# Three-layer perceptron: SP's wait in the turns of three-tile pieces, split into a wait for the check and a shorter wait for TensorE

## What was changed

In rounds 1 to 4 SP waited, before the load of slot s, for TensorE to have finished `(s + 1) * T + LEAD + 1` tiles of the ring's previous turn. Now it waits for one tile less, and first for `x_checked` to have passed the slot's three tiles. So that both waits use one count, `x_checked` starts LEAD (1) higher: ScalarE's warm-up activation adds LEAD to it, and the other two waits on it ask for LEAD more. The loads and the computation are the same.

```diff
             def free_of_early(e, n):
-                sp.wait_ge(x_checked, early * RING - RING + -(-(e + n) // T) * T)
+                sp.wait_ge(x_checked, early * RING - RING + -(-(e + n) // T) * T + LEAD)
                 sp.wait_ge(tiles_summed[halves - 1], early * RING - RING + (e + n + LEAD))
+
+            def free_of_group(r, s):
+                count = r * RING + ((s + 1) * T + LEAD - RING)
+                sp.wait_ge(x_checked, count)
+                sp.wait_ge(tiles_summed[halves - 1], count)
...
             with sp.Fori(1, early) as r:
                 for s in range(slots):
-                    free(r, s * T, T, T)
+                    free_of_group(r, s)
                     load(r, s)
...
-            dve.wait_ge(x_checked, rounds * RING)
+            dve.wait_ge(x_checked, rounds * RING + LEAD)
...
-            nc.scalar.activation(table_warm[:], zeros[:, 0:1], ACT.Relu)
+            nc.scalar.activation(table_warm[:], zeros[:, 0:1], ACT.Relu).then_inc(x_checked, LEAD)
```

## The computation

```python
# r_x (512, 12288), W1 (256, 12288), W2 (32, 256), Wout (1, 32)
h1 = jax.nn.relu(jnp.dot(x, W1.T) + b1)
h2 = jax.nn.relu(jnp.dot(h1, W2.T) + b2)
out = jnp.dot(h2, Wout.T) + bout
```

## The kernel as it stood

| what | before |
|---|---|
| median of 3 runs | 101.93 us (101.9 to 104.17) |
| profiled execution, its own time | 101.53 us |
| its span in the trace | 99.7 us |
| TensorE matmuls busy | 95.5 us, 96% |
| VectorE busy | 70.6 us, 71% |
| ScalarE busy | 78.7 us, 79% |
| bytes moved | 37.81 MB, mean 379 GB/s |
| DMA queue q1, share of 16 engines | 91.8% |
| chain that ended last, by engine | PE 90%, DMA 5%, DVE 1%, ACT 1% |
| 1152 KB load, issue to landing (median) | 5.5 us |
| 768 KB load, issue to landing (median) | 6.2 us |

### One profiled run, no edit

The page is one execution under the profiler, slowest core; times in us unless marked ns, Lnnn a source line. Parts: engine busy times, 40 slices in busy tenths (PEclk is TensorE's granted clock), DMA queues, the critical chain, the costliest instruction groups (busy, mean ns, idle before and its releaser), DMA issues.

```text
span 99.7 us, 1482 instructions
## 1 busy us (share of the span) xinstructions
PE 95.5 (96%) x416; PEld 71.8 (72%) x416; DVE 70.6 (71%) x179; ACT 78.7 (79%) x119; POOL 0.2 (0%) x4
## 2 busy tenths in 40 slices
PE   5989999999999999999999999999999999999971
PEld 1338788777777777777777777888888888777830
DVE  1067777887777777787777779778678778778741
ACT  5068888988888888898888889989889889989820
POOL 0000000000000000000000000000000000000000
PEclk9999999999999999999999999999999999999998
DMA  3999999999999999999999999999999999999000
GB/s 52 371 436 436 429 425 418 421 425 429 433 418 414 421 429 433 421 421 418 418 425 433 421 414 409 424 414 421 419 414 424 412 419 421 412 424 379 5 3 7
DMA packets 5770, 37.81 MB, mean 379 GB/s; under 512 B 772, under 2 KB 776, under 8 KB 3336
## 3 DMA queue, kind: packets, MB, share of 16 engines
q1 hardware_dynamic: 5768, 37.79, 91.8%
HBM read 37.79 MB, written 0.00 MB: 379 GB/s over the span
## 4 chain that ended last, share of the span: by engine, by line
PE 90%; DMA 5%; DVE 1%; ACT 1%; issue 0%; SPq 0%; ACTq 0%
PE h_ps L213 89%; DMA landing<-xw 5%; PE h_ps L224 1%; ACT h L353 1%; DVE x_r L268 0%; SPq L151 0%; PE y_ps L231 0%; DVE h L314 0%; DVE y L318 0%; ACTq L352 0%
## 5 line engine op out<-in xcount | busy, mean ns | idle before, releaser
L213 PE MATMUL h_ps<-x_r,w_lo 128*128 128x512 f32 x192 | 75.7, 394 | 0.3 <-DVE x_r L268 0.3
L213 PE MATMUL h_ps<-x_r,w_hi 128*128 128x512 f32 x192 | 75.3, 392 | 0.0
L268 DVE CAST x_r<-landing 128x512 fp32r<-128x512 f32 x96 | 37.4, 423 | 17.5 <-DMA landing<-xw 10.3
L338 ACT ACTIVATE low_copy<-landing 128x1536 bf16<-128x1536 uint16 (+1 forms) x38 | 48.1, 1265 | 0.0
L213 PEld LDWEIGHTS h_ps<-x_r,w_lo 128*128 128x128 f32 x192 | 36.0, 188 | 14.5 <-DVE x_r L268 3.9
L213 PEld LDWEIGHTS h_ps<-x_r,w_hi 128*128 128x128 f32 x192 | 36.1, 188 | 5.5
L336 ACT ACTIVATE w_hi<-landing 128x768 fp32r<-128x768 f32 (+1 forms) x38 | 28.4, 747 | 12.7 <-DMA landing<-xw 9.5
L271 DVE TENSOR_TENSOR w_lo<-landing,w_hi 128x256 fp32r<-128x256 f32 x76 | 35.8, 490 | 2.4
L338 ACT ACTIVATION_READ_ACCUMULATOR low_copy<-landing x38 | 7.1, 187 | 0.0
L204 PE MATMUL h_ps<-zeros 128*128 128x512 bf16 x10 | 4.5, 631 | 0.0
L296 DVE TENSOR_TENSOR w_lo<-landing,w_hi 128x256 fp32r<-128x256 f32 x1 | 0.4, 424 | 4.6 <-ACT w_hi L357 4.6
(11 more groups left out here) (13 smaller groups left out, 2.1 us busy)
## 6 DMA issues: line engine op xcount, KB each, us to landing
landing<-xw SPq DMA_DIRECT2D x19, 1152.0 KB, 5.5
landing<-late_xw SPq DMA_DIRECT2D x17, 768.0 KB, 6.2
landing<-xw SPq DMA_DIRECT2D x1, 896.0 KB, 4.6
landing<-late_xw SPq DMA_DIRECT2D x1, 640.0 KB, 6.4
landing<-xw SPq DMA_DIRECT2D x1, 384.0 KB, 5.0
held<-consts SPq DMA_DIRECT2D x1, 36.0 KB, 6.2
out<-y SPq DMA_DIRECT2D x1, 2.0 KB
```

Source lines behind the costliest of these rows:

```text
L213: last = nc.tensor.matmul(h1_ps[:, m, :], w[:, at + m * P:at + (m + 1) * P], x, start=False, stop=False, skip_group_check=True)
L268: return nc.vector.tensor_copy(x_of(x_r, e), raw_x(e))
L338: nc.scalar.activation(x_of(low_copy, e, n), low, ACT.Copy, accum_out=low_sums[:, bass.ds(column, 1)]).then_inc(x_checked, n)
```

## Timing with the edit

The kernel now needs 2.0% more time.

The change made the kernel slower: 104.36 us median of 6 runs (103.69 to 107.34) against 102.25 us (101.9 to 104.79) for the kernel before in the same runs; the ratio is 1.0198, 95% interval 1.0144 to 1.0251. The ratios here leave out, of each kernel, the runs over 1.5% above its fastest. In a later set the unaltered changed kernel took 105.35 us against 101.67 us, ratio 1.0375 (1.0316 to 1.0434). The second set says by how much the loss itself varies from set to set; its sign does not. The kernel before doesn't always keep to its median: in its 28 runs in all sets it took 101.49 to 102.29 us 25 times, and 104.17, 104.79 and 105.5 us once each; no trace of such a run was kept. The changed kernel was never under 103.69 us in ten runs.

A forecast was written before the change was run, and what follows sets the result against it. The prediction took TensorE to bound the turns of three tiles. At most 0.2 us less at the seams and nothing in the late turns took 101.93 to 101.7 us, 8 times in 10 between 100.9 and 102.3 us.

The forecast's parts named there:

- TensorE sets the pace in the turns of three-tile pieces: Turns of three tiles: TensorE has the chain of work without a break for 88.42 us and bounds the kernel there.
- the step of 0.233 us: TensorE's matmuls within a three-tile group: eleven steps take 2.56 us, 0.233 us each, read as TensorE's own pace.
- the 0.01 us read at the one step where a new piece begins: TensorE meeting a new group's x: that step takes 0.24 us, so late landing costs about 0.01 us per group.
- Loads are issued about 0.9 us earlier: SP's wait before each of 16 loads: one tile less, four matmuls or 0.93 us, so issue comes about 0.9 us earlier.
- the check, whose wait was added, was never last: SP's added wait: ScalarE's check ends at 44.82 us, before TensorE's awaited tile near 46.8, so the earlier issue isn't undone.
- The loads, issued earlier, spend that time behind the transfers already in flight: DMA queue: loads issued about 0.9 us earlier only wait that long behind transfers in flight, which run at 421 GB/s.
- The gain of 0.2 us where TensorE passes from piece to piece: Seams between groups at TensorE: at most 16 x 0.01 = 0.2 us less.
- The strongest way to the other side: Deeper queue shares the DMA engines, TensorE's next piece lands later: 0.05 us at 16 seams, 102.7 us; no own chance given.

## Review

### Why the prediction was wrong

The prediction was 101.7 us within 100.9 to 102.3, with chances of 0.96 for a change of less than 2% and 0.02 for slower by more. Measured: 104.36 us, ratio 1.0198 (1.0144 to 1.0251), and in a second set 1.0375. The time lies outside the range in both.

**The main cause.** The earlier issue of the loads disturbed a DMA stream that itself set the kernel's pace. With the changed kernel's very instructions and only the wait constants put back by one tile, the kernel took 101.96 us against 101.67 (ratio 1.0023, 0.9998 to 1.0049); unaltered it took 105.35 us in the same set. In a trace of the kernel with the constants put back, 11 packets took over 500 ns; in two traces of the changed kernel 59 and 55 did. In the first trace of the changed kernel four pieces land 0.44, 0.28, 0.54 and 0.97 us late, together 2.23 of the 2.4 us by which the span grew.

**"TensorE sets the pace in the turns of three-tile pieces": this step failed; the transfers did.** It was read from a chain that is 90% TensorE and from a matmul step that had no visible gap. The kernel before has rows that decide it, which the prediction didn't look at. First, the second, third and fourth of its pieces went into empty slots, issued at 1.68, 2.14 and 8.06 us, long before the stream came to them, and VectorE's roundings begin as far apart there as anywhere later. The timeline of VectorE in the kernel before:

```profile
9.06 0.76 DVE L268 CAST x_r<-landing 128x512 fp32r<-128x512 f32 x2 [0.55 <-DMA landing<-xw]
...
11.86 0.76 DVE L268 CAST x_r<-landing 128x512 fp32r<-128x512 f32 x2 [0.56 <-DMA landing<-xw]
...
14.65 0.76 DVE L268 CAST x_r<-landing 128x512 fp32r<-128x512 f32 x2 [0.54 <-DMA landing<-xw]
```

Steps of 2.80 and 2.79 us: that is the transfers' own pace. 1152 KB in 2.79 us is 1.18 MB / 2.79 us = 423 GB/s, and the later stretches of three-tile pieces have 421 to 425.

Second, TensorE alone is faster. From the starts of its matmuls in the kernel before, the 192 steps from 18.02 to 62.59 us, all with three-tile pieces, take 0.232 us each, 2.79 us for the twelve of a piece. The 96 steps from 62.59 to 84.38 us, with two-tile pieces and at the same granted clock of 1.00, take 0.227 us each, which would be 2.72 us for twelve. TensorE begins on every three-tile piece 0.6 to 0.7 us after it landed. On the first two-tile piece it begins 1.5 us after the landing; it works this lead of the transfers off, and once it is down to 0.7 us the step is 0.231 us again. The waits of its weight loads for VectorE's rounding go with that. From 20 to 60 us, and from 60 to 95 us:

```profile
PEld h_ps L213 <- DVE x_r L268: 2.4, 14, 0.2
...
PEld h_ps L213 <- DVE x_r L268: 0.2, 1, 0.2
```

So the step of 0.233 us, taken for TensorE's own, already had the wait for the landing in it: about 0.06 us per piece, spread over its matmuls, and not the 0.01 us read at the one step where a new piece begins. In the turns of three-tile pieces a late landing goes on to the end, as TensorE has no landed piece ahead to work on. The Trainium skill, "DMA: Bandwidth & Descriptors", section "Where 436 GB/s comes from", puts the ceiling of the port side at 435 GB/s. The trace's 421 to 425, with a peak slice of 436, agrees, and marks the stream as near its limit.

**"Loads are issued about 0.9 us earlier": right in the first turns.** The first two changed loads were issued at 10.92 and 13.69 us instead of 11.93 and 14.70, 1.0 us earlier, and the check, whose wait was added, was never last, as the prediction had it. SP's waits in the changed kernel (total, times, longest) have TensorE behind all sixteen:

```profile
SPq L153 <- PE h_ps L220: 35.0, 16, 2.7
```

Later the gain in the moment of issue was eaten by the late landings.

**"The loads, issued earlier, spend that time behind the transfers already in flight": this step failed.** It took a deeper queue for neutral. Issue to landing grew from 5.5 to 6.9 us, by more than the shift, and packets grew long: 1728 ns at worst against 508. Each load counts its semaphore up 16 times as its parts land; from first to last of these took 0.43 us before, 0.9 us or more in that trace of the changed kernel from the load before the first early one on, and 2.58 us at worst.

**The gain of 0.2 us where TensorE passes from piece to piece didn't show.** With half of the shift, the landings kept their steps of 2.77 to 2.79 us but for one, and the kernel took 102.13 us against 101.61: since the transfers already ran without a pause, an earlier issue couldn't make them land sooner.

**The strongest way to the other side was the one that came, with its size wrong.** The prediction named it: the deeper queue, and the piece that TensorE needs next lands later. It priced it at 0.05 us at each of the 16 loads, 0.8 us in all. Measured in that trace were four events of 0.28 to 0.97 us, 2.23 us in all, and its chance was put too low.

**What stays open** is why the moment matters to single packets. It is no simple rule of depth or of distance: relative to the kernel before, 0.4 us earlier costs 0.55%, a full tile earlier 2.0 to 3.8%, a full tile later 5.2%, and with only four of the sixteen loads early the kernel took 106.41 us (104.64 to 107.3) against 101.67. Later is a case of its own, as there the queue also had gaps in which it moved nothing. In the changed kernel the early issue falls before the piece two ahead has given its first increment (13.69 us against 14.05), with half of the shift among its increments (42.30 us against 42.14 to 42.58), in the kernel before just behind them (14.70 us against 14.62). But in the turns of two-tile pieces the kernel before also issues loads before and among those increments, and its loads wait in a queue as long as the changed kernel's: up to 6.6 us from issue to landing, against 6.4 to 7.4. It shows no long packets there. Nor are the places all chance: in both traces of the changed kernel load 18 (the head's first is 0) is the worst, and with four of the sixteen early it is late by as much, 3.75 us behind the one before it. Whether the order in which the engines fetch their descriptors, the memory that they read, or something else lengthens a packet wasn't tried.

### What to carry to other kernels

In this ring, fed as fast as its transfers went, releasing a buffer earlier didn't raise the rate, and it cost. To see such a case before the change, compare landing to landing in the first loads, which wait for nobody, with the steady state: here they agreed, 2.79 us, and the transfers bound the kernel though the chain named TensorE. Compare also an engine's step where it is fed just in time with its step where it has work in hand, 0.232 against 0.227 us here. The moment of issue is then worth a scan over the waits at hand, measured, since one tile either way was 2% to 5% here. Watch the distance between the first and the sixteenth increment of a load: each step by which it grew in the changed kernel was a late landing, while the first increments hardly moved. And take more than one run: three of the 28 runs of the kernel before took 104 us or more.

### What was not expected of the hardware

- The share of the DMA engines is not a measure of their work: 93.7% at 297 GB/s beside 100.7% at 422 GB/s in the same four microseconds of the two kernels, as long packets count as busy.
- A delay among the sixteen increments of a load is kept for many loads. In the changed kernel the first and last increments of a load stayed 1.11 to 1.12 us apart through seven loads in a row (landings from 26.5 to 43.2 us), without growing or shrinking, until the next long packet.
- Issuing a 1152 KB load one tile later than before left 5.0 to 5.3 us from issue to landing in most of the run, and cost 5.2%; the kernels one tile early and one tile late are about 1.9 us of issue moment apart, less than the 2.78 us of one piece.
